# Attention images with all four score banks at once, small-tile masks and shorter routing work on VectorE

**Profile.** How to read it: one execution, slowest core, us unless ns; L and a number is a source line. 1 busy time by engine, 2 the same in 40 slices (tenths; PEclk the granted TensorE clock), 3 DMA queues, 4 the chain that set the end, 5 groups by cost and what they waited for, 6 DMA issues and landing times. The chain is left out here.

```text
span 526.2 us, 11431 instructions
## 1 busy us (share of the span) xinstructions
PE 460.2 (87%) x2946; PEld 351.4 (67%) x2974; DVE 331.4 (63%) x1065; ACT 278.2 (53%) x902; POOL 244.1 (46%) x273
## 2 busy tenths in 40 slices
PE   1687989989998999987638999999999999988796
PEld 1556666766666676755226888888888888863564
DVE  4682658998999999888662444444444444440897
ACT  3284778888777888873202444554444454540000
POOL 1111110556555666666770555666655555561000
PEclk9996989999999999998777999999999999997799
DMA  8999940111111111112223659567668657742996
GB/s 272 349 346 303 294 116 2 62 63 60 62 63 62 62 62 62 63 70 82 101 100 107 202 176 305 183 191 244 199 211 273 194 171 221 208 141 104 398 388 257
DMA packets 56471, 89.82 MB, mean 171 GB/s; under 512 B 7719, under 2 KB 43690, under 8 KB 56400
## 3 DMA queue, kind: packets, MB, share of 16 engines
q1 hardware_dynamic: 44016, 61.62, 37.7%
q0 software_dynamic: 10080, 25.29, 13.4%
q10 hardware_dynamic: 2304, 2.10, 1.2%
HBM read 83.93 MB, written 40.82 MB: 237 GB/s over the span
## 5 line engine op out<-in xcount | busy, mean ns | idle before, releaser
L419 POOL DMA_INDIRECT y_rows<-y,xring x114 | 112.1, 984 | 89.0 <-issue 79.6
L1048 PE MATMUL ps<-wring,prob 128*128 x456 | 118.6, 383 | 0.0
L1009 DVE TENSOR_TENSOR probt<-probt,ps 128x128 f32<-128x128 f32 x114 | 32.8, 288 | 108.2 <-issue 93.1
L1048 PEld LDWEIGHTS ps<-wring,prob 128*128 128x128 f32 x456 | 78.7, 193 | 6.1
L474 ACT ACTIVATE prob<-ps,nmax 128x128 f32<-128x128 f32 x256 | 69.7, 391 | 4.1 <-DVE nmax L706 3.3
L1048 PE MATMUL ps<-wring,probt 128*128 x228 | 68.2, 382 | 0.0
L572 ACT COPY prob<-ps 128x256 f32<-128x256 f32 x115 | 42.8, 372 | 47.9 <-PE ps L1279 46.8
L577 ACT ACTIVATE probt<-ps 128x128 f32<-128x128 f32 x114 | 31.6, 277 | 57.3 <-PE ps L1048 57.3
L1002 DVE TENSOR_SCALAR y<-ps,xring 128x256 f32<-128x256 f32 x114 | 54.6, 479 | 4.6 <-DMA y_rows<-y,xring 3.2
L389 POOL DMA_INDIRECT slot_rows<-row,slot_ix x48 | 50.7, 1056 | 13.7 <-issue 13.4
L389 POOL DMA_INDIRECT slot_rows<-xring,slot_ix x48 | 50.4, 1050 | 14.0 <-issue 13.7
(11 more groups left out here) (173 smaller groups left out, 784.9 us busy)
## 6 DMA issues: line engine op xcount, KB each, us to landing
wring<-wexp SPq DMA_DIRECT2D x115, 384.0 KB
xring<-slot_rows SPq DMA_DIRECT2D x115, 129.0 KB, 2.8
x_sb<-y_rows SPq DMA_DIRECT2D x16, 768.0 KB, 6.3
slot_rows<-pads SPq DMA_DIRECT2D x1, 8256.0 KB, 33.8
x_sb<-x SPq DMA_DIRECT2D x3, 2048.0 KB, 17.7
slot_rows<-pads SPq DMA_DIRECT2D x5, 516.0 KB, 8.9
x_sb<-x SPq DMA_DIRECT2D x4, 512.0 KB, 5.2
out<-h_all ACTq DMA_DIRECT2D x16, 128.0 KB, 5.7
```

Source lines behind the costliest of these rows:

```text
L419: nc.gpsimd.indirect_dma_start(out=y_dram, out_offset=bass.IndirectOffsetOnAxis(ap=xring[:, q, TO_AT:TO_AT + 1].bitcast(I32), axis=0), in_ ...
L1009: nc.vector.tensor_tensor(hm[:, t % 2, :], silu[:, t % 2, :], psS[t % 2][:, INTER:2 * INTER], ALU.mult).then_inc(S("h_ready"), 1)
L1048: return nc.tensor.matmul(*a, **k)
```

**Timings so far.**

| what | value |
|---|---|
| time, median of three runs | 525.67 us (524.69 to 527.56) |
| profiled execution's own time | 527.95 us |
| its span in the profile | 526.2 us |
| mean granted TensorE clock | 0.951 of full speed |
| busy share of the span, PE / DVE / ACT / POOL | 87% / 63% / 53% / 46% |
| image pipeline at its steady rate, roughly | 90 to 240 us of the span |
| expert tiles, from the first loads to the last tile | 275 to 476 us |

**Reference program.**

```python
def _L0_tok_ref(x, w1, b1, w2, b2):          # x: (16, 4, 128, 256)
    w = x.sum(axis=1).mean(axis=2)
    h = jax.nn.gelu(w @ w1.T + b1)
    w = (h @ w2.T + b2).reshape(B, C, G).transpose(2, 0, 1)
    w = jax.nn.softmax(w, axis=0)
    return jnp.einsum('bgcd,gbc->bcd', x, w)  # (16, 128, 256)

def _L0_attn_ref(x, W_qkv, b_qkv, W_o, b_o):  # 16 heads of 16
    qkv = x @ W_qkv.T + b_qkv
    scores = jnp.einsum('bqhd,bkhd->bhqk', Q, K)
    scores = jnp.where(causal, scores, -jnp.inf)
    probs = jax.nn.softmax(scores / sqrt(hd), axis=-1)
    out = jnp.einsum('bkhd,bhqk->bqhd', V, probs).reshape(B, S, H)
    return out @ W_o.T + b_o

def _moe_forward(...):                        # 2048 tokens, 64 experts, 6 of them each
    shared = jax.nn.silu(x @ sg_w.T) * (x @ su_w.T) @ sd_w.T
    scores = jax.nn.sigmoid(x @ gate_w.T) + gate_bias
    # the 4 best of 8 groups of experts, then the 6 best experts in them
    topk_w, topk_i = lax.top_k(masked_scores, K)
    topk_w = topk_w / (topk_w.sum(axis=-1, keepdims=True) + 1e-08)
    routed = jnp.einsum('eti,ehi,te->th', h, ed_w, comb)
    return shared + routed

h = _L0_tok_ref(x, ...)
h = h + _L0_attn_ref(_layernorm(h), ...)
h = h + _L0_ffn_ref(_layernorm(h), ...)
```

**Patch.** Only the image pipeline is changed.

- An image's four banks are filled together: 16 mask matmuls, each with 32 rows and 32 columns of weights and 512 columns of data, then eight score matmuls that go round the four row strips. Before, it was two times two mask matmuls with the identity and four score matmuls on two strips.
- There are four probability buffers and four transposed ones instead of two and two. They lie in the ring for the experts' weights, which is not yet in use; buffers of the expert stage that had lain in the old ones have places of their own.
- Every engine's part of a step is in a new order; the scores of image b + 1 come behind two of the four value products of image b, when all four banks of image b have been copied out. The semaphores of the chains on VectorE count through instead of being cleared at each step.
- In the placing, three VectorE operations on 128x384 elements become six fused ones on 128x64 (compare with a scalar, multiply, sum). The copy of the destinations into the rows goes from VectorE to GpSimd.
- GpSimd scatters all six choices of an image in one go at every step, and the first shared-expert products stand at the ends of two steps.

The diff, cut to its core (the old bodies of the steps are in the listing above):

```diff
-for _name, _n in (("ident", P), ("causal", P), ("before", P), ("half", 2), ("ebase", E),
+for _name, _n in (("ident", P), ("after", 32), ("fill", 4 * P), ("before", P), ("half", 2), ("ebase", E),
...
-        prob = sb("prob", [P, 2, GH, P])
-        probt = sb("probt", [P, 2, GH, P])
+        xt = sb("xt", [P, 2, KT, P])
+        silu = sb("silu", [P, 2, P])
+        hm = sb("hm", [P, 2, P])
+        ht = sb("ht", [P, 2, P])
...
+        at = NG * D
+        prob = spare[:, at:at + NGRP * GH * P].rearrange("p (g j k) -> p g j k", g=NGRP, j=GH)
+        at += NGRP * GH * P
+        probt = spare[:, at:at + NGRP * GH * P].rearrange("p (g j k) -> p g j k", g=NGRP, j=GH)
...
-        xt = prob[:, :, 0:KT, :]
-        silu, hm, ht = probt[:, :, 0, :], probt[:, :, 1, :], probt[:, :, 2, :]
...
+        TURN_AT, PV_AT = (0, 2, 1, 3), (0, 1, 3, 2)
+
+        def nth(img, g, order=TURN_AT):
+            return NGRP * img + order.index(g) + 1
+
+        def in_all(img):
+            return NGRP * (img + 1)
...
+            def dest(d):
+                wait(pool, scattered[d % NROW], 16 * TOPK * (d // NROW))
+                at = C_AT["dest"][0] + TOPK * d
+                nc.gpsimd.tensor_copy(row_of(d)[:, :, TO_AT:TO_AT + 1].rearrange("p k o -> p (k o)").bitcast(I32),
+                                      const_sb[:, at:at + TOPK].bitcast(I32)).then_inc(S("dest_ready"), 1)
...
+            def exp(img, g):
+                act.wait_ge(S("nmax_ready"), nth(img, g))
+                wait(act, S("prob_transposed"), nth(img - 1, g))
+                for j in range(GH):
+                    last = nc.scalar.activation(prob[:, g, j, :], psQ[g][:, j * P:(j + 1) * P], ACT.Exp,
+                                                bias=nmax[:, g, j:j + 1])
+                last.then_inc(S("exp_done"), 1)
+
+            def turn(img, g):
+                act.wait_ge(S("prob_transposed"), nth(img, g))
+                wait(act, S("pv_done"), nth(img - 1, g, PV_AT))
+                nc.scalar.copy(probt[:, g].rearrange("p a k -> p (a k)"), psQ[g][:]).then_inc(S("probt_ready"), 1)
...
+            def step(b):
+                on(exp, b, 0)
+                on(values, b + 1)
+                on(exp, b, 2)
+                on(x2_copy, b - 2)
+                on(xn_copy, b + 2)
                 if b == -2:
                     mixing_tanh(1)
                     mixing_exp(1)
...
                 if b in PART_AT:
                     mixing_tanh(PART_AT[b])
...
+                if b > 1 and b - 1 in PART_AT:
+                    mixing_exp(PART_AT[b - 1])
+                on(exp, b, 1)
+                on(exp, b, 3)
+                for img in ACT_SUMS.get(b, ()):
+                    sum_image(img)
+                on(gate_tanh, b - 2)
+                on(o_copy, b - 1)
+                on(turn, b, 0)
+                on(turn, b, 2)
+                on(turn, b, 1)
+                on(turn, b, 3)
+                on(keys_queries, b + 2)
+                if b == 0:
+                    mixing_exp(2)
+                on(attended, b)
+                if b == NB + 1:
                     shared_silu(0)
...
-                elif k == 4:
-                    nc.vector.tensor_tensor(wjunk[:], key[:].unsqueeze(1).to_broadcast([P, TOPK, E]),
-                                            key8[:, 0:TOPK].unsqueeze(2).to_broadcast([P, TOPK, E]),
-                                            ALU.is_equal).then_inc(S("d_chain"), 1)
-                elif k == 5:
-                    dve.wait_ge(S("d_chain"), 3)
-                    nc.vector.tensor_tensor(wjunk[:], wjunk[:], masked[:, q, 0:E].unsqueeze(1).to_broadcast([P, TOPK, E]),
-                                            ALU.mult).then_inc(S("d_chain"), 1)
-                elif k == 6:
-                    dve.wait_ge(S("d_chain"), 4)
-                    nc.vector.reduce_sum(wraw[:], wjunk[:], axis=AX).then_inc(S("d_chain"), 1)
...
+            def match_weights(e):
+                dve.wait_ge(S("keyed"), 3 * e + 2)
+                for k in range(TOPK):
+                    last = nc.vector.scalar_tensor_tensor(out=wjunk[:, k, :], in0=key[:], scalar=key8[:, k:k + 1],
+                                                          in1=masked[:, e % 2, 0:E], op0=ALU.is_equal, op1=ALU.mult,
+                                                          accum_out=wraw[:, k:k + 1])
+                last.then_inc(S("keyed"), 1)
...
+            def step(b):
                 if b == 1:
...
                     weights(2)
                     dve.wait_ge(weights_in["gbias"], 16)
                     lk(nc.vector.tensor_scalar(gbias_half[:], gbias_sb[:], 0.5, None, ALU.add))
...
+                on(den_of, b - 1)
+                if b >= 0:
+                    on(norm1, b + 2)
+                on(normalise, b - 1)
+                on(key_of, b - 3)
+                if b in PART_AT:
+                    hidden(PART_AT[b])
+                if b > 1 and b - 1 in PART_AT:
+                    shift(PART_AT[b - 1])
+                on(nmax_of, b, 1)
+                on(nmax_of, b, 3)
+                on(key_mask, b - 3)
+                on(mix, b + 3, 0)
+                on(key_top, b - 3)
+                on(mix, b + 3, 1)
+                on(slots_of, b - 3)
+                on(mix, b + 3, 2)
+                on(match_weights, b - 3)
+                on(scored, b - 2)
+                on(top_guard, b - 3)
+                on(group_max, b - 2)
+                on(mix, b + 3, 3)
+                on(group_sort, b - 2)
+                on(stats1, b + 3)
+                on(group_cut, b - 2)
+                on(top_inverse, b - 3)
+                on(variance1, b + 3)
+                on(group_keep, b - 2)
                 if b == -1:
                     for img in DVE_SUMS[-1]:
                         sum_image(img)
...
+                on(add_projected, b - 1)
+                on(mask_scores, b - 2)
+                on(stats2, b - 1)
+                on(top_of, b - 2)
+                on(variance2, b - 1)
                 if b in PART_AT:
                     gelu(PART_AT[b])
                 if b > 1 and b - 1 in PART_AT:
                     weights(PART_AT[b - 1])
+                on(top_cut, b - 2)
+                on(weigh_rows, b - 3)
+                on(select, b - 2)
+                on(top_sum, b - 2)
+                if b == 0:
+                    shift(2)
+                on(nmax_of, b + 1, 0)
+                on(nmax_of, b + 1, 2)
+                on(norm2, b - 1)
...
+            def scores(img):
+                pe.wait_ge(S("qk_ready"), img + 1)
+                wait(pe, S("probt_ready"), in_all(img - 1))
+                for j in range(4):
+                    for g in range(NGRP):
+                        mm(psQ[g][32 * j:32 * j + 32, :], after_b[32 * g:32 * g + 32, :],
+                           fill_b[32 * g:32 * g + 32, j].rearrange("p a k -> p (a k)"), start=True, stop=False)
+                for m in range(2):
+                    for g in range(NGRP):
+                        last = mm(psQ[g][:, m * 2 * P:(m + 1) * 2 * P], qt[32 * g:32 * g + 32, img % 2, m, :],
+                                  kpair[32 * g:32 * g + 32, img % 2, m, :, :].rearrange("p a k -> p (a k)"),
+                                  start=False, stop=m == 1)
+                last.then_inc(S("scores_done"), 1)
+
+            def turn(img, g):
+                pe.wait_ge(S("exp_done"), nth(img, g))
+                for j in range(GH):
+                    last = nc.tensor.transpose(psQ[g][:, j * P:(j + 1) * P], prob[:, g, j, :], ident)
+                last.then_inc(S("prob_transposed"), 1)
+
+            def pv(img, g):
+                pe.wait_ge(S("probt_ready"), nth(img, g))
+                if g == 0:
+                    pe.wait_ge(S("v_ready"), img + 1)
+                    wait(pe, S("ot_ready"), img)
+                for j in range(GH):
+                    last = mm(psO[32 * j:32 * j + 32, g * P:(g + 1) * P],
+                              vaug[:, img % 2, 2 * g + j % 2 + 8 * (j // 2), :], probt[:, g, j, :], start=True,
+                              stop=True)
+                last.then_inc(S("pv_done"), 1)
+
...
+            def positions(e, mixing):
+                pe.wait_ge(S("sel_ready"), e + 1)
+                wait(pe, S("added"), min(e + 2, NB))
+                wait(pe, S("counted"), e)
+                mixing()
+                mm(psC[:, 0:E], before_b[:], sel_b[:, e % 2, :], start=True, stop=False)
+                mm(psC[:, 0:E], ones_b[:], selsum[:, 0:E], start=False, stop=True).then_inc(S("pos_done"), 1)
...
+            def step(b):
+                def mixing():
+                    if b in PART_AT:
+                        mixing_in(PART_AT[b])
+                    if b - 1 in PART_AT:
+                        mixing_out(PART_AT[b - 1])
+
+                if b == 0:
+                    pe.wait_ge(S("bias_joined"), 1)
+                    mixing()
                 if b == 2:
```

(114 more changed lines are left out.)

539 lines of the change are left out of this document (174 added, 365 removed).

**Effect.** The kernel after the change takes 497.13 us (median of ten runs, 495.72 to 500.26) against 525.92 us for the kernel before on the same chips.

A forecast was written before the change was run, and what follows sets the result against it. VectorE was taken to bound the kernel while images stream through, TensorE just behind. The period would go from 13.3 to about 12.3 us, 1.0 us less for some 15 steps: 525.7 - 15 = 511 us, range 500 to 522.

The forecast's parts named there:

- VectorE's work per image: Image pipeline: VectorE's busy time of about 12.4 us per image would fall to about 11.9 us.
- fewer stalls between dependent VectorE operations: Image pipeline, VectorE: with these the period becomes about 12.3 us, 1.0 us less, for some 15 steps.
- The price of the fused operations: Placing on VectorE: six fused operations on 64 elements take 1.3 us for 1.65, perhaps less back to back.
- TensorE's terms: Image pipeline: scores about 1.2 us in all, 16 masks no dearer than four; TensorE drops from 12.2 to about 11.2 us.
- The rival: TensorE's 16 mask matmuls do not overlap: 3.4 us instead of 0.85, about 533 us; slower by over 0.5% had chance 0.11.
- ScalarE's loop: Image pipeline: four exponentials, four copies out, scores, value products and the next exponentials in one loop, about 12 us.

**Why the prediction was wrong.**

It forecast 511 us, between 500 and 522; 497.13 us was measured. The direction and the place were right (the image pipeline, with VectorE setting the rate), and the size was half of what came. It took 1.0 us off each of 15 steps, which makes 2 us for the first two periods of the image pipeline and 11 us for the eleven behind them. In the traces they lost 12.4 and 18.2 us. So two terms were mis-sized: VectorE's work per image, and the start of the pipeline, which had no term of its own.

**Main cause of the outcome.** VectorE, which sets the rate, gets through an image in less time, and the largest part of that which a run isolates is that its operations stand in another order. In the eleven periods from image 2 to image 13 it was busy for 11.96 us per image and idle for 1.11 before, and busy for 10.93 and idle for 0.49 after. In the last periods of the new kernel, where no token mixing is added, it has no idle time at all and the period is 10.64 us. With the dependent operations of VectorE's routing and placing put back in a row in the new kernel, it took 509.2 us instead of 496.5, 12.8 us more for the same operations. With GpSimd's addition of the output bias left out of both orders the difference is 6.5 us. VectorE's busy time fits this smaller figure: of the 1.03 us that it fell per image, about 0.6 are left for the order when the cheaper matching and the moved copy are taken off, and the experiment gives the order 0.69 us without the addition and 1.00 with it. Putting other parts back one at a time cost 6.0 us for the mask matmuls and 3.0 us for the three-operation match, and moving one token-mixing part alone in the old kernel gained 4.6 us. By the totals the order and the masks are therefore close; in the eleven periods the order is ahead, with 0.60 us per image against 0.34 for the masks and 0.15 for the match, of 1.66.

The four parts make 20.1 of the 28.2 us by which the two kernels differ on the chip of these runs, or 26.4 with the 12.8 us. They were measured from two different kernels, so they need not add up. Between 2 and 8 us, by the fitting figure 8, are left for what no run isolated: the four probability buffers with the joint filling of the banks, the new order of the other engines, and the image sums that now stand behind one of ScalarE's copies.

**VectorE's work per image was mis-sized.** The prediction took it from 12.4 to 11.9 us, 0.5 us less, by counting the operations that were dropped or made cheaper. Over the eleven periods it fell from 11.96 to 10.93 us, 1.03 us less, and the period went from 13.07 to 11.41 us, where 13.3 to 12.3 had been forecast. The prediction never priced the order. A small operation that waits for the one ahead of it starts 0.18 to 0.19 us behind it; among independent neighbours it starts 0.07 to 0.08 us behind. About ten such operations stand in an image's routing and placing. Between the two orders, both without GpSimd's bias addition, VectorE was busy for 11.20 and 10.51 us per image in the eleven periods: 0.69 us that only the order makes. The prediction had only "fewer stalls between dependent VectorE operations" for this, and with it 0.5 us less idle time per image. That part was about right: the idle time fell by 0.62 us, of which 0.38 are the gaps of under 0.1 us between one operation and the next. What it left out is that the busy time falls too. The price of the fused operations was right: six took 1.2 us, 1.3 had been forecast, for 1.65 before.

**Collisions with GpSimd were not looked for.** In the new kernel with the old order the scoring ran beside GpSimd's bias addition (0.80 us instead of 0.22) and the weighing of the rows beside a scatter (0.59 instead of 0.22). Without the bias addition the old order costs 6.5 us more than the new one, not 12.8, so about half of what this experiment charges to the order goes away with the addition. The stretched records account for only a part of that half, and where the rest arises is not shown. Between the kernels before and after, the lengthening differs by about 1 us only (17.9 against 16.8 us for the four affected operations over all images), so it was a small part of the measured gain. It shows that an order has to be judged against GpSimd's as well. The Trainium skill, "SBUF — State Buffer", section "Who interferes with whom", says that a VectorE instruction with two inputs in SBUF contends with a GpSimd instruction that reads SBUF, and that a `tensor_scalar` can take the shared ports too, when its operands meet certain conditions. The traces agree: the scoring has two SBUF inputs and ended 0.10 us after the GpSimd addition next to it, and the 128x6 `tensor_scalar` ended 0.14 us after the scatter's descriptor work.

**The prediction spread the gain evenly over 15 steps, and the first two were not like the others.** It took 1.0 us from each. From image 0 to image 2 the pipeline took 35.9 us before and 23.5 us after, 12.4 us less. VectorE waited 3.3 us for a tanh that stood at the end of ScalarE's step, TensorE waited 3.1 us for VectorE, and the granted clock was 0.51, the 1.2 GHz level, in the 9.5 us behind that. Moving this mixing part alone in the old kernel shortened the two periods by 6.9 us. Then two sums of whole images still stood ahead of a copy that the gate needs, and VectorE waited 5.5 us. The new order has them behind that copy but ahead of the gate's tanh, and VectorE still waits 3.25 us. That second part is seen in the traces and was not tested by itself. The identity masks put back made the two periods 1.2 us longer and VectorE's old order left them as they were, so about 4.3 of the 12.4 us stay without a run of their own.

**TensorE's terms were right or too careful.** The rival, that the 16 small mask matmuls would run one after the other for 3.4 us, did not come: they took 0.44 us, so row and column tiles ran at the same time. The four identity matmuls cost the kernel 6.0 us in their place: with them the score matmuls start 0.37 us later behind the masks and the period is 0.34 us longer, so TensorE's path is only just behind VectorE's. The prediction had the masks as no gain at all. The score matmuls on four strips took 1.15 us for an image, 1.2 had been forecast. TensorE was busy for 10.7 us per image, 11.2 had been forecast. By the Trainium skill, "TensorE: Matmul & The Clock Gate", section "Why this matters for your kernels", 16 such tiles of 32x32 with 512 columns run 10.6 times as fast as one after the other, in 660 ns; the 0.44 us here are shorter still, and no run here timed them one by one.

**ScalarE's loop, summed to 12 us, was no limit.** The period went to 10.64 us where no token mixing is added. The prediction gives only the total of that sum, so which of its parts was too long stays open. The trace shows one overlap that shortens the loop: ScalarE copies the keys of another image from 147.57 to 149.22 us, while TensorE fills the banks with masks and scores from 147.95 to 149.47 us.

**What to carry to other kernels.**

When an engine that works in order is the one that sets the rate, count the time from one start to the next and not the lengths: a chain of small dependent operations pays about 0.1 us more for each link than the same operations with independent work between them, and reordering leaves the operations themselves as they are. Look for operations whose mean is far above that of others of their size, and for what GpSimd does at that moment. And read the first and last rounds of a pipeline by themselves; a wait there can cost as much as several steady rounds, above all where TensorE stands still and comes back at its lower clock.

**What the runs showed of the hardware.**

- Sixteen bf16 matmuls of 32 rows, 32 columns of weights and 512 columns of data, on the 16 tiles of the array, took 0.44 us together; three of 128 rows and 128 columns with the same data width took 0.81 us.
- A VectorE `scalar_tensor_tensor` with an accumulated sum over 64 elements shows as two records, 0.28 us and 0.08 us, but six of them start 0.20 to 0.21 us apart.
- A `tensor_scalar` on only 6 elements took 0.59 us beside the descriptor work of a GpSimd scatter, and an operation of 64 elements 0.80 us beside a GpSimd addition of 0.73 us; both ended 0.10 to 0.14 us after the GpSimd operation.
- The Trainium skill, "VectorE: DVE Perf Modes", section "Rules for kernel authors", says of chained operations that one should minimize their count and not the semaphores. Here VectorE's records rose from 41 to 49 per image (two operations more, and six reads of an accumulator) and the time fell. With the same operations, only the order of the dependent ones was worth 6.5 to 12.8 us, so for this mix of very small operations the measurement decides.
